# A fused graph and expert network on one core: GpSimd's gathers four steps later from the third graph on, and softplus added to the rows in two operations

## The chip, the cores and the metric

The kernel runs on one core of one Trainium2 chip. The metric is the time of one execution on the device, in microseconds (us). A core has TensorE (PE in the profile; its weight loads are PEld), VectorE (DVE), ScalarE (ACT), GpSimd (POOL) and SyncE (SP), each with its own stream of instructions in order, which wait for one another by semaphores. On the DMA side, SP issues the plain transfers and GpSimd the gathers and scatters by an index.

## The reference, cut to what matters

Eight graphs of 1024 nodes with 128 features, in f32. Four layers, each behind a layer norm and added to x:

```python
x = x + _L0_gnn_ref(_layernorm(x), adj, ...)    # stage A: aggregate, 128->512, RMS norm, silu, 512->128
x = x + _L0_ffn_ref(_layernorm(x), ...)         # stage B: 8 experts, top 2 of them per node
x = x + _L1_gnn_ref(_layernorm(x), adj, ...)    # stage C
x = x + _L1_ffn_ref(_layernorm(x), ...)         # stage D: routed and shared weights, two layers
...
def _L0_ffn_ref(x, ...):
    ...
    for e in range(E):
        h = jax.nn.gelu(jnp.einsum('bsd,dh->bsh', xn, W1[e]) + b1[e], approximate=False)
        y_e = jnp.einsum('bsh,hd->bsd', h, W2[e]) + b2[e]
        y = y + y_e * w_full[..., e, None]
...
def _L1_gnn_ref(x, adj, gamma, beta, W_self, W_neigh):
    ...
    A_norm = s_out[:, :, None] * adj * s_in[:, None, :]
    L = eye[None, :, :] - A_norm
    neighbor = jnp.einsum('bij,bjf->bif', L, xn)
    pre = xn @ W_self + neighbor @ W_neigh
    return jax.nn.softplus(pre)
```

The kernel computes softplus(v) as max(v, 0) + ln(1 + exp(-|v|)).

## The kernel before, in words

The nodes are 64 tiles of 128 (T = 64), 8 tiles (TB) to a graph g = 0 to 7; x stays in SBUF for all of them. Stage A runs over the 64 tiles and sorts each node's normalised row to its two experts in DRAM. Stage B takes the experts' rows in 46 blocks of 512 and writes each block's results to DRAM (expert_out). Its results of graphs 0 to 3 are in one tensor, those of 4 to 7 in a second one, and the first may be read while the second is still being made.

Stages C and D are one software pipeline, written out by hand. All engines walk over the same steps, from 0 to 109; in a step each engine emits, in a fixed order, the pieces of work that are due: `tile(k)` in step s is tile s - k. From step 26 (MAIN) on stage B is over on VectorE, ScalarE and TensorE, and C and D run alone; before that their first pieces ride along with B's last blocks. GpSimd has no part in B, and walks its steps as fast as its waits allow. Semaphores alone couple the engines, so the step is an order on each engine, and not a time.

What a graph g of stage C goes through, with n = 8g its first tile (LATE = 5 is added where g is 2 or more):

- GpSimd gathers the two expert rows of each node, `emit` in `stage_cd_pool`: in step n + i + 5 (LAG_GATHER) two indirect DMAs for tile i (L1014), and with i = 0 first a copy of the graph's indices (L1010), which waits until the buffer's last graph but one has been combined. Graph 4 is the first that needs the whole of B.
- VectorE, `emit_front_dve`, from step n + 12 (+ LATE): with i = 0 and 2 it adds the gathered rows of half a graph to x, eight operations of 128x128 (L1079, "combination"); with i = 1 and 3 it takes the statistics of the half (L1088, L1093); with i = 4 and 5 it normalises (L1101 and L1108; L1108 needs the factors).
- GpSimd makes the factors 1/sqrt(var + eps) of the graph (L998, L1000) in step n + 15 (+ LATE), ahead of the gathers of the same step.
- TensorE: the product with the adjacency (L1187, four matmuls of 128x512 a step) in step n + i + 26, into one PSUM bank per half graph, which VectorE empties with L1055 in step +4 (`MAIN + 4`) before the next half may start; the two products with the layer's weights (L1203, L1204) in `MAIN + 5`.
- Softplus, per half graph (512 columns): ScalarE takes Abs (L1152) and Exp (L1154) in step `MAIN + 9`, last of its work in the step, and Ln (L1158) in `MAIN + 10`; Exp and Ln each load their table first, as the D stage's Relu lies between. VectorE adds max(v, 0) (L1060) in `MAIN + 11` and adds the sum to x (L1065) in `MAIN + 12`, both at the start of its step. Below, "step +10" is `MAIN + 10`, and so on.

Stage D starts at step 39 (D_START): D tile k is tile k, in step 39 + k and those behind it. In its first step VectorE takes its statistics (L1228, L1239) and GpSimd, as its first work of the step, its factor (L1252, L1254); a step later VectorE makes z (L1243), a step later TensorE transposes it (L1296). Then come Relu layers and expert weights that SP loads per tile and VectorE adds to the shared ones (L1235), and at last TensorE's output product (L1302, L1303), which VectorE adds to x (L1224); the next L1302 waits for that.

## Time and profile before

| | |
|---|---|
| runs (three) | 896.05 us median, 896.04 to 899.28 |
| the profiled execution | 893.21 us, of which the span is 891.3 us |
| TensorE busy | 794.5 us, 89% |
| VectorE, ScalarE, GpSimd busy | 635.8, 557.9, 506.6 us (71%, 63%, 57%) |
| the chain that ended last | TensorE 56%, VectorE 14%, GpSimd 13%, issue 9% |
| gathers (L1014) | 128, 145.3 us busy |

The span is what the profile covers, from the first to the last instruction of the execution; the execution's own time is 1.9 us more. Every time in the text is counted from the start of the span. "Idle before" in a row stands in brackets, with what ended it: `[3.46 <-DMA work<-expert_out,work]` is an idle time of 3.46 us that ended when this DMA landed. A row with x8 is eight operations in one. The clock (PEclk) is what TensorE was granted: 1.00 is 2.4 GHz, 0.50 is 1.2 GHz.

### The profile page before, as it was taken

How to read it: one execution, taken by the hardware profiler on the slowest of the kernel's cores; microseconds unless marked ns; L12 is line 12 of the kernel's file. 1: busy time of each engine (PE TensorE's matmuls, PEld its weight loads, DVE VectorE, ACT ScalarE, POOL GpSimd, SP SyncE). 2: the span in 40 equal slices, each digit the busy share in tenths (PEclk: the TensorE clock that was granted, in tenths of full speed). 3: DMA queues.
4: the chain of work that ended last, by engine and by line, in shares of the span. 5: the costliest groups of instructions: out<-in, count | busy, mean ns of one | idle time of the engine just before them, and what ended most of it. 6: DMA issues, size and time to landing. Idle time of an engine off the chain costs nothing.

```text
span 891.3 us, 22490 instructions
## 1 busy us (share of the span) xinstructions
PE 794.5 (89%) x6665; PEld 652.3 (73%) x6665; DVE 635.8 (71%) x2253; ACT 557.9 (63%) x1232; POOL 506.6 (57%) x697
## 2 busy tenths in 40 slices
PE   2999998999789996887998879499999999999987
PEld 2888886888678884655776655278878887887986
DVE  5658888788888776885778985386777767654663
ACT  0747766777567775655776642356767676766674
POOL 2324787888678777485055777787766632111220
PEclk9979999999999999999999999699999999999999
DMA  9713435051418214687888859667777866534453
GB/s 375 297 49 142 183 129 214 28 220 49 193 44 304 78 40 159 186 269 229 243 242 239 235 156 391 238 203 249 247 270 240 275 230 218 186 96 120 133 176 119
DMA packets 107322, 171.40 MB, mean 192 GB/s; under 512 B 10788, under 2 KB 73828, under 8 KB 105668
## 3 DMA queue, kind: packets, MB, share of 16 engines
q1 hardware_dynamic: 99012, 153.18, 51.2%
q0 software_dynamic: 8192, 16.79, 6.1%
q8 instruction: 56, 0.92, 0.4%
q14 instruction: 62, 0.51, 0.2%
HBM read 134.51 MB, written 29.39 MB: 184 GB/s over the span
## 4 chain that ended last, share of the span: by engine, by line
PE 56%; DVE 14%; POOL 13%; issue 9%; ACT 3%; DMA 2%; SPq 1%; DVEq 1%; ACTq 1%; POOLq 0%
PE ps L1289 11%; PE ps L1187 9%; PE ps L1584 6%; PE ps L795 5%; PE ps L811 4%; POOL expert_rows L537 4%; POOL work L1014 4%; PE ps L1606 3%; PE ps L1302 3%; PE ps L1279 3%; PE ps L1594 3%; PE ps L783 2%; PE ps L1600 2%; POOL work L1502 1%; PE ps L1203 1%
## 5 line engine op out<-in xcount | busy, mean ns | idle before, releaser
L1014 POOL DMA_INDIRECT work<-expert_out,work x128 | 145.3, 1135 | 41.0 <-issue 33.1
L537 POOL DMA_INDIRECT expert_rows<-work x128 | 136.4, 1065 | 43.4 <-issue 28.9
L1584 PE MATMUL ps<-work,adjT 128*128 128x129 f32 x1024 | 133.5, 285 | 9.1 <-DVE work L1387 9.1
L1289 PE MATMUL ps<-tables,espace 128*128 128x128 f32 x1024 | 133.1, 276 | 3.4 <-DVE espace L1235 1.8
L1584 PEld LDWEIGHTS ps<-work,adjT 128*128 128x128 f32 x1024 | 124.3, 198 | 9.1 <-issue 9.1
L1187 PE MATMUL ps<-adjT,work 128*128 128x512 f32 x256 | 124.3, 610 | 4.2 <-DVE work L1055 4.2
L1289 PEld LDWEIGHTS ps<-tables,espace 128*128 128x128 f32 x1024 | 124.3, 192 | 4.3 <-issue 2.2
L1252 POOL TENSOR_SCALAR work<-work 128x1 f32<-128x1 f32 x64 | 18.9, 296 | 136.2 <-DVE work L1239 73.2
L823 ACT ACTIVATE adjT<-ps,eb 128x512 f32<-128x512 f32 x92 | 58.2, 684 | 54.6 <-PE ps L795 50.7
L1270 ACT ACTIVATE tables<-ps,btab 128x128 f32<-128x128 f32 x256 | 79.5, 366 | 20.6 <-issue 10.6
L1235 DVE TENSOR_TENSOR espace<-espace,ws 128x512 f32<-128x512 f32 x128 | 82.0, 681 | 10.3 <-DMA espace<-in_wr 10.3
L795 PE MATMUL ps<-adjT,espace 128*128 128x512 f16 x276 | 69.9, 391 | 8.7 <-issue 7.6
L1526 ACT ACTIVATE work<-work 128x512 f32<-128x512 f32 x64 | 40.4, 632 | 57.7 <-DVE work L1442 57.6
L811 PEld LDWEIGHTS ps<-work,adjT 128*128 128x128 f16 x1104 | 65.9, 98 | 12.2 <-issue 2.3
L1594 PE MATMUL ps<-w,work 128*128 128x512 f16 x192 | 54.1, 392 | 21.3 <-DVE work L1442 20.7
L1187 PEld LDWEIGHTS ps<-adjT,work 128*128 128x128 f32 x256 | 44.5, 193 | 38.7 <-issue 38.2
L1606 PE MATMUL ps<-w,work 128*128 128x128 f32 x512 | 68.7, 278 | 2.1 <-DVE x L1451 2.1
L811 PE MATMUL ps<-work,adjT 128*128 128x128 f16 x1104 | 69.5, 220 | 1.1 <-issue 1.1
L1261 ACT COPY espace<-ps 128x128 f32<-128x128 f32 x64 | 16.8, 262 | 80.7 <-PE ps L1296 80.7
L1534 ACT ACTIVATE work<-adjT 128x1024 bf16<-128x1024 f32 x64 | 66.8, 1044 | 0.0
L1606 PEld LDWEIGHTS ps<-w,work 128*128 128x128 f32 x512 | 63.5, 195 | 2.3 <-issue 2.3
L1456 DVE SCALAR_TENSOR_TENSOR work<-work,epsx,ps 128x128 f32<-128x128 f32 (+1 forms) x128 | 38.6, 343 | 36.6 <-PE ps L1584 36.6
(192 smaller groups left out, 1759.0 us busy)
## 6 DMA issues: line engine op xcount, KB each, us to landing
adjT<-in_adjT SPq DMA_DIRECT2D x65, 512.0 KB, 5.6
espace<-in_wr SPq DMA_DIRECT2D x64, 512.0 KB, 4.5
adjT<-in_adjT SPq DMA_DIRECT2D x7, 4096.0 KB, 14.3
adjT<-expert_rows SPq DMA_DIRECT2D x46, 256.0 KB, 3.1
expert_out<-work SPq DMA_DIRECT2D x46, 256.0 KB, 3.5
work<-espace SPq DMA_DIRECT2D x46, 128.0 KB, 3.1
expert_rows<-work SPq DMA_DIRECT2D x18, 256.0 KB, 3.0
espace<-s_out_rows SPq DMA_DIRECT2D x8, 512.0 KB, 6.2
```

The lines of the kernel that those rows point to most:

```text
L537: G.indirect_dma_start(xs_rows, bass.IndirectOffsetOnAxis(slot[:, ring, k, i:i + 1], 0), zhl[:, ring, i, :], None).then_inc(r_scat[phase(t ...
L795: mm = M.matmul(ps[:, 1 + 2 * (t.n % 2) + c, 0:TS], ew1[:, bass.ds(e * 2 + w, 1), c * P:(c + 1) * P].rearrange("p a b -> p (a b)"), zTb[:, ...
L811: mm = M.matmul(ps[:, 5 + t.n % 2, s * D:(s + 1) * D], hhl[:, t.n % 3, a, c * TS + s * P:c * TS + (s + 1) * P], w2t[:, t.n % W2R, k * D:(k ...
L1014: G.indirect_dma_start(yg[:, par, i, k, :], None, y_rows[q], bass.IndirectOffsetOnAxis(places[:, par, i, k:k + 1], 0)).then_inc(c_gath[par ...
L1187: mm = M.matmul(agg, xsC[:, par, m], adjT[:, slot_of(t.g), h * HALF:(h + 1) * HALF, m * P:(m + 1) * P], start=(m == 0), stop=(m == TB - 1))
L1235: V.tensor_tensor(w, w, ws[:, l * HB:(l + 1) * HB], ALU.add).then_inc(d_weff[l], 1)
L1270: ins = S.activation(hD[l][:, t.s % 2, c * P:(c + 1) * P], ps[:, D_H[l], c * P:(c + 1) * P], ACT.Relu, bias=bias)
L1289: mm = M.matmul(ps[:, D_H[l + 1], c * P:(c + 1) * P], wr[:, t.n % WRR, l, k * HE + c * P:k * HE + (c + 1) * P], hD[l][:, t.s % 2, k * P:(k ...
L1534: S.activation(junk_n.rearrange("p (a b) -> p a b", b=P), adjT[:, p, :, i * P:(i + 1) * P], ACT.Identity, accum_out=dout[:, t.n:t.n + 1]). ...
L1584: mm = M.matmul(ps[:, t.s % 2, 0:D + 1], adjT[:, p, i, m * P:(m + 1) * P], xn[:, p * TB + m, :], start=(m == 0), stop=(m == TB - 1))
L1594: M.matmul(bank, aggT[:, t.s % 2, a], w1[:, w], start=(n == 0), stop=False)
L1606: M.matmul(ps[:, 6, 0:D], sT[:, t.s % 2, c * P:(c + 1) * P], w2[:, c, :], start=(c == 0), stop=False)
```

## The change

The gathers of graphs 2 to 7 come at tile(9) instead of tile(5), by the same helper that already delays their other early work. In the softplus, max(v, 0) is added to x directly, in step +10 and behind the wait for Abs (c_exp at 2 half + 1); the logarithm is added to x in step +12, behind the wait for Ln. Both are still one operation of 128x512 each.

```diff
--- before.py
+++ after.py
@@ -883,7 +883,7 @@
         FRONT, MAIN = TB + 4, 3 * TB + 2
         TURN = FRONT + 4
         AHEAD, LATE = 2, 5
-        LAG_GATHER = 5
+        LAG_GATHER, LATE_GATHER = 5, 4
         C_AGG, C_TR, C_O0, C_O1 = 0, 7, 2, 3
         D_TR, D_O, D_H = 7, 1, (4, 5, 6)
         LAG_C = MAIN + 12
@@ -917,13 +917,21 @@
 
             return LATE if g >= AHEAD else 0
 
-        def front_tile(tile, lag):
+        def by_graph(tile, lag, more):
 
             t = tile(lag)
             if t and t.g < AHEAD:
                 return t
-            t = tile(lag + LATE)
+            t = tile(lag + more)
             return t if t and t.g >= AHEAD else None
+
+        def front_tile(tile, lag):
+
+            return by_graph(tile, lag, LATE)
+
+        def gather_tile(tile):
+
+            return by_graph(tile, LAG_GATHER, LATE_GATHER)
 
         def c_transposes_before(step):
 
@@ -998,7 +1006,7 @@
                     G.tensor_scalar(mvC[:, :, 1], mvC[:, :, 1], 1.0 + LN_EPS, LN_EPS * LN_EPS, ALU.mult, ALU.add).then_inc(c_pv, 1)
                     pool.wait_ge(c_pv, t.g + 1)
                     G.tensor_tensor(rsC, mvC[:, :, 1], mhalf[:, 0:TB], ALU.pow).then_inc(c_rs, 1)
-                if t := tile(LAG_GATHER):
+                if t := gather_tile(tile):
                     par, i = t.s // TB, t.s % TB
                     q = phase(t)
                     if t.n == T0S[q]:
@@ -1053,13 +1061,14 @@
                 dve.wait_ge(c_sb[t.g % 2], 16 * (t.g // 2 + 1))
                 at_least(dve, c_pre, t.n - TB + HALF)
                 V.tensor_tensor(aggTs[:, h], ps[:, C_AGG], sB[:, t.g % 2, h * HALF * D:(h + 1) * HALF * D], ALU.mult).then_inc(c_scale, 1)
-            if (t := tile(MAIN + 11)) and t.n % HALF == 0:
+            if (t := tile(MAIN + 10)) and t.n % HALF == 0:
                 half = t.n // HALF
-                h = half % 2
-                dve.wait_ge(c_ln, half + 1)
-                V.scalar_tensor_tensor(soft[:, h], ps[:, C_O0 + h], 0.0, soft[:, h], ALU.max, ALU.add).then_inc(c_sp, 1)
+                dve.wait_ge(c_exp, 2 * half + 1)
+                xg = x[:, t.n:t.n + HALF, :].rearrange("p t d -> p (t d)")
+                V.scalar_tensor_tensor(xg, ps[:, C_O0 + half % 2], 0.0, xg, ALU.max, ALU.add).then_inc(c_sp, 1)
             if (t := tile(MAIN + 12)) and t.n % HALF == 0:
                 half = t.n // HALF
+                dve.wait_ge(c_ln, half + 1)
                 dve.wait_ge(c_sp, half + 1)
                 xg = x[:, t.n:t.n + HALF, :].rearrange("p t d -> p (t d)")
                 V.tensor_tensor(xg, xg, soft[:, half % 2], ALU.add).then_inc(c_x, 1)
```

GpSimd, from the factors of g = 1 (step 23) to D tile 0's factor (step 39). Before, starting with the gathers behind those factors (L998 and L1000 are a graph's factors, L1010 the copy of indices, L1014 the gathers, L1252 a D tile's factor, L1254 its second part):

```order
L1014 DMA work<-expert_out,work 128x128 x4
L998 TENSOR_SCALAR work<-work 128x8
L1000 TENSOR_TENSOR work<-work,mhalf 128x8
L1014 DMA work<-expert_out,work 128x128 x12
L1010 COPY work<-back 128x16
L1014 DMA work<-expert_out,work 128x128 x14
L998 TENSOR_SCALAR work<-work 128x8
L1000 TENSOR_TENSOR work<-work,mhalf 128x8
L1014 DMA work<-expert_out,work 128x128 x2
L1010 COPY work<-back 128x16
L1014 DMA work<-expert_out,work 128x128 x4
L1252 TENSOR_SCALAR work<-work 128x1
```

And now, where the same instructions are L1006 and L1008, L1018, L1022, L1261:

```order
L1006 TENSOR_SCALAR work<-work 128x8
L1008 TENSOR_TENSOR work<-work,mhalf 128x8
L1018 COPY work<-back 128x16
L1022 DMA work<-expert_out,work 128x128 x16
L1018 COPY work<-back 128x16
L1022 DMA work<-expert_out,work 128x128 x6
L1006 TENSOR_SCALAR work<-work 128x8
L1008 TENSOR_TENSOR work<-work,mhalf 128x8
L1022 DMA work<-expert_out,work 128x128 x6
L1261 TENSOR_SCALAR work<-work 128x1
```

The factors of g = 1 had four gathers of g = 2 ahead of them and 12 behind; now all 16 come behind. The factors of g = 2 had 14 gathers of g = 3 ahead of them, and now have 6; from there to D tile 0's factor there were six gathers and a copy, and now are six gathers.

VectorE, steps 96 to 98, where the last half graph's softplus stands among the D stage's work. Before (L1060 and L1065 are the two softplus operations):

```order
L1224 TENSOR_TENSOR x<-x,ps 128x128
L1228 BN_STATS work<-x 128x6
L1235 TENSOR_TENSOR espace<-espace,ws 128x512 x2
L1239 BN_AGGR work<-work 128x2
L1243 TENSOR_SCALAR espace<-x,work 128x128
L1060 SCALAR_TENSOR_TENSOR work<-ps,work 128x512
L1224 TENSOR_TENSOR x<-x,ps 128x128
L1228 BN_STATS work<-x 128x6
L1235 TENSOR_TENSOR espace<-espace,ws 128x512 x2
L1239 BN_AGGR work<-work 128x2
L1243 TENSOR_SCALAR espace<-x,work 128x128
L1065 TENSOR_TENSOR x<-x,work 128x512
```

And now (L1068 and L1074; the others' numbers are 9 higher):

```order
L1068 SCALAR_TENSOR_TENSOR x<-ps,x 128x512
L1233 TENSOR_TENSOR x<-x,ps 128x128
L1237 BN_STATS work<-x 128x6
L1244 TENSOR_TENSOR espace<-espace,ws 128x512 x2
L1248 BN_AGGR work<-work 128x2
L1252 TENSOR_SCALAR espace<-x,work 128x128
L1233 TENSOR_TENSOR x<-x,ps 128x128
L1237 BN_STATS work<-x 128x6
L1244 TENSOR_TENSOR espace<-espace,ws 128x512 x2
L1248 BN_AGGR work<-work 128x2
L1252 TENSOR_SCALAR espace<-x,work 128x128
L1074 TENSOR_TENSOR x<-x,work 128x512
```

The first operation has moved one step up, ahead of the previous step's L1224, and waits for c_exp; Ln (c_ln) is awaited by the second one, which stays where it was.

## Rows read from the trace of the kernel before

**Rows 1.** Busy time by stages: window, us, busy (count) per engine, PEclk, DMA share, GB/s
```profile
560.00:570.00 10.00, 1.08 (x6) 0.60 (x4) 2.99 (x12) 4.86 (x12) 7.78 (x9) 0.67 0.95 345
570.00:580.00 10.00, 6.30 (x17) 3.55 (x18) 5.78 (x17) 2.94 (x6) 8.32 (x12) 0.64 0.32 91
...
600.00:700.00 100.00, 100.00 (x671) 80.69 (x670) 70.66 (x237) 68.70 (x188) 69.32 (x87) 1.00 0.76 248
```

**Rows 2.** Timeline of GpSimd, 523 to 572 us: start, duration, instruction, idle before
```profile
523.61 0.97 POOL L998 TENSOR_SCALAR work<-work 128x8 f32<-128x8 f32 x1 [1.28 <-DVE work L1093]
...
526.52 1.23 POOL L1014 DMA_INDIRECT work<-expert_out,work  x1 [0.19 <-issue]
...
531.15 0.95 POOL L1014 DMA_INDIRECT work<-expert_out,work  x1 [0.30 <-issue]
...
541.16 0.95 POOL L1014 DMA_INDIRECT work<-expert_out,work  x1 [0.31 <-issue]
...
543.11 0.97 POOL L1014 DMA_INDIRECT work<-expert_out,work  x1 [0.79 <-POOL work L1010]
...
560.75 0.20 POOL L998 TENSOR_SCALAR work<-work 128x8 f32<-128x8 f32 x1
...
562.90 1.07 POOL L1014 DMA_INDIRECT work<-expert_out,work  x1 [0.19 <-issue]
...
571.16 0.25 POOL L1252 TENSOR_SCALAR work<-work 128x1 f32<-128x1 f32 x1
```

**Rows 3.** Timeline of VectorE, 537 to 586 us
```profile
537.43 2.35 DVE L1079 SCALAR_TENSOR_TENSOR x<-work,gw,x 128x128 f32<-128x128 f32 x8 [3.46 <-DMA work<-expert_out,work]
...
546.72 2.33 DVE L1079 SCALAR_TENSOR_TENSOR x<-work,gw,x 128x128 f32<-128x128 f32 x8 [1.70 <-DMA work<-expert_out,work]
...
550.21 0.38 DVE L1093 BATCH_NORM_AGGREGATE work<-work 128x2 f32<-128x6 f32 x4
...
562.81 2.24 DVE L1108 SCALAR_TENSOR_TENSOR work<-work,lng 128x128 f32<-128x128 f32 x8 [8.01 <-POOL work L1000]
...
572.11 0.40 DVE L1243 TENSOR_SCALAR espace<-x,work 128x128 f32<-128x128 f32 x1 [6.01 <-POOL work L1254]
...
578.14 0.68 DVE L1055 TENSOR_TENSOR work<-ps,espace 128x512 f32<-128x512 f32 x1
...
583.45 2.31 DVE L1079 SCALAR_TENSOR_TENSOR x<-work,gw,x 128x128 f32<-128x128 f32 x8
```

**Rows 4.** Timeline of TensorE, 554 to 581 us
```profile
554.35 1.96 PE L1187 MATMUL ps<-adjT,work 128*128 128x512 f32 x4 [1.60 <-DVE work L1055]
...
572.56 0.48 PE L1296 MATMUL ps<-ident,espace 128*128 128x128 f32 x1 [11.49 <-DVE espace L1243]
...
578.96 1.96 PE L1187 MATMUL ps<-adjT,work 128*128 128x512 f32 x4 [1.14 <-DVE work L1055]
```

**Rows 5.** Line L1060: what ended VectorE's idle time before it (us, times)
```profile
  ACT work L1158: 69.7, 15
```

**Rows 6.** Timeline of VectorE in the tail
```profile
831.18 0.29 DVE L1224 TENSOR_TENSOR x<-x,ps 128x128 f32<-128x128 f32 x1 [1.34 <-PE ps L1303]
...
838.19 0.69 DVE L1060 SCALAR_TENSOR_TENSOR work<-ps,work 128x512 f32<-128x512 f32 x1 [4.46 <-ACT work L1158]
```

**Rows 7.** Timeline of TensorE in the tail
```profile
839.23 0.68 PE L1302 MATMUL ps<-wo,tables 128*128 128x128 f32 x4 [1.25 <-DVE x L1224]
...
855.61 0.68 PE L1302 MATMUL ps<-wo,tables 128*128 128x128 f32 x4 [1.25 <-DVE x L1224]
```

**Rows 8.** Timeline of ScalarE in the tail: Abs and Ln
```profile
831.96 0.60 ACT L1152 ACTIVATE work<-ps 128x512 f32<-128x512 f32 x1
...
837.53 0.63 ACT L1158 ACTIVATE work<-work 128x512 f32<-128x512 f32 x1
```

**Rows 9.** Line L1014, the gathers: durations in ns (min/median/max), and time to landing
```profile
L1014 POOL DMA_INDIRECT work<-expert_out,work x128: 942/1064/2392, 454.4 to 716.0; - x128
...
DMA to landing us min/median/max: 2.6/4.9/5.6
```

## The prediction

> **What bounds the kernel now.** I read the busy time by stages first, then the chain of waits, then the timelines of four engines where TensorE is not full. From 600 to 700 us TensorE is busy for the whole 100 us at full clock; from 560 to 570 it is busy for 1.08 us of 10, and its clock is 0.67 there and 0.64 in the next ten [rows 1]. The change can give time only where TensorE idles: at the turn from the expert stage to the last stages (530 to 580 us), and behind about 834 us, where the graph products run out.
>
> At the turn GpSimd is the long pole. The reader should see in its timeline an almost unbroken row of gathers from 526.52 us on, one every 1.25 us (eight from 531.15 to 541.16), in which three things stand that others need: the layer-norm factors of the third graph (g = 2) at 560.75, and the first token tile's factors of the last stage (D tile 0) at 571.16 [rows 2]. VectorE has the statistics of g = 2 ready at 550.59 (550.21 + 0.38), yet starts the line L1108, which needs the factors, at 562.81, after 8.01 us of idling; it idles 6.01 us more until L1243, which needs D tile 0's factors, at 572.11 [rows 3]. TensorE waits for that L1243: 11.49 us, until 572.56 [rows 4]. The order puts 14 gathers of g = 3 (steps 29 to 35) ahead of the factors of step 36, and four gathers of g = 4 (steps 37 and 38) ahead of D tile 0 (step 39).
>
> **The gathers, part by part.** Nothing is removed; the gathers of g = 2 to 7 come four steps later, one tile (two gathers) a step, each graph's copy of indices with its first tile.
>
> 1. Ahead of the factors of g = 1 (start 523.61, ended by 526.3) stood a copy and four gathers of g = 2. They go behind. They cost nothing there, since GpSimd still waited 1.28 us for VectorE [rows 2]; it now waits some 7.3 us (1.28 + 4 x 1.25 + 1.0 for the copy, item 3), also at no cost.
> 2. Behind those factors, before D tile 0, stood 12 gathers of g = 2, a copy, 14 of g = 3, the factors of g = 2, two gathers, a copy, four gathers: 32 gathers and two copies. Now: copy, 16, copy, 6, factors, 6: 28 gathers and two copies. Four fewer, 4 x 1.25 = 5.0 us.
> 3. The price is a later g = 2. A copy delays the next gather by 1.0 us (541.16 + 0.95 to 543.11 [rows 2]). The first gather starts at 527.5 instead of 526.52, and the last at 541.16 + 1.0 + 5.0 = 547.15, 6.0 later. Today VectorE's second combination waits for that last gather and starts at 546.72, 5.56 us after its issue; it now starts at 552.7. From there to the statistics' end are 3.87 us today (to 550.59) [rows 3]; the softplus operation that comes ahead of them in step 36 adds about 0.6. They end at 557.2 instead of 550.6.
> 4. GpSimd finishes the six gathers of g = 3 at 549.1 + 5 x 1.25 + 0.95 = 556.3, so it waits 1.1 us more, until 557.4. The factors take to 559.55 (562.90 less 560.75 is 2.15 [rows 2]), the six gathers behind them 7.2 us, to 566.75. D tile 0's factors start at 566.8 instead of 571.16: **4.35 us earlier**. VectorE is ready for them: behind the statistics come L1101 (eight operations of the shape of L1108's, so 2.2), L1055 and L1065 (0.65 each), and L1108 from 560.7 to 562.9; D tile 0's statistics end 1.1 us behind it, as today (565.05 to 572.11 - 6.01 = 566.1).
> 5. TensorE today stops 1.60 us at L1055 of step 38 and goes on at 554.35 [rows 4]. L1055 now follows the late statistics: it ends at about 560.0, and TensorE's three steps behind it (6.7 us, 554.35 to 572.56 - 11.49 = 561.07) end at 566.9. They fit ahead of the new L1243 at 567.8. The one stall of 11.5 us becomes two, of about 5 and 1.4 us.
> 6. In step 42 TensorE waits for VectorE anyway (1.14 us at 578.96, until the L1055 of 578.14 is done [rows 3, 4]). So the 4.35 us carry over, whatever the clock in between is: the slow clock costs TensorE time there, but the wait behind takes it up. I count 0 for the clock; the bound is a further 1.1 us, the length of that wait.
> 7. The copy for g = 4 moves from step 37 to step 41 and sits there between D factors: 1.0 us late for steps 42 to 44. TensorE uses a tile's z a step after VectorE makes it, so I count 0 (bound 1.0). The gathers of g = 7 now end at step 72, where TensorE is full; 0.
>
> **Softplus.** Per half graph VectorE still does two operations of 128x512. Before, max(x, 0) of the product was added to the logarithm in step +11, behind the wait for Ln, and the sum to x in step +12. Now max(x, 0) goes to x in step +10, behind the wait for Abs, and Ln is awaited in step +12. The wait for Ln is 69.7 us in 15 of the 16 halves [rows 5]. While TensorE is full, that idling costs nothing, and taking it away gives nothing. In the tail it does cost: L1060 starts at 838.19 after 4.46 us, the D stage's addition L1224 stands behind it, and TensorE waits 1.25 us for L1224 at 839.23 and again at 855.61 [rows 6, 7]. Abs ended at 832.56, Ln only at 838.16 [rows 8]. With the new order VectorE waits in step +10 from 829.84 (831.18 - 1.34 [rows 6]) to 832.56, so that this step's L1224 starts at 833.2 instead of 831.18; the next one, which stood behind L1060 until 838.8, is then no longer held, and in step +12 Ln is long done: **2 x 1.25 = 2.5 us**. Bounds: 0, if ScalarE, busy throughout with its two table loads, ends last anyway; 3.5, if what follows it moves up too.
>
> **The sum** is 4.35 + 2.5 = 6.85 us. The profiled execution took 893.21 us (span 891.3), so it would take 886.4. Its time is 2.84 below the median of the runs, 896.05; against that I forecast 896.05 - 6.85 = **889.2 us**.
>
> At one place a rule speaks against this. Gathers took 942 ns at least, 1064 in the median and 2392 at most [rows 9]; the one that starts 0.09 us behind L1108 took 1.07 us [rows 2, 3], 0.12 more than one alone. I take that row. The Trainium skill (SBUF — State Buffer, Who interferes with whom) says that a VectorE instruction with two SBUF inputs contends with a GpSimd one that reads SBUF, and that the second one is blocked until the first ends. By that rule the gathers of steps 36 to 38 could lose up to the 2.2 us that the eight L1108 take.
>
> **Rivals.**
> - Only the turn gives (12%). For it: ScalarE's chain in the tail has two table loads per half. Against it: TensorE's 1.25 us are put down to L1224, not to ScalarE. 896.05 - 4.35 = 891.7.
> - The port (5%). Gathers beside VectorE's two-input operations take up to 2.39 us, as the slowest one did, and D tile 0 comes 2.2 us later: 891.4. Against it: the 1.07 us above. This is the page's rule.
> - Late data (6%). The second half of g = 3 is now gathered in steps 37 to 40, the last issued at about 572, and VectorE combines it in step 43, at 583.45 - 4.35 = 579.1 [rows 3]. Landing takes 4.9 us in the median and 5.6 at most [rows 9], so about 1.5 us are left. If the gather takes 10 us there, the turn's gain is gone: 893.5.
> - **Slower** (7%): the wait for Abs. It stands in step +10 ahead of L1224, the D statistics and L1243. Abs is ScalarE's last work of step +9. If VectorE stands so long there that GpSimd's factors and then z come late for TensorE, some 14 of the 16 halves pay. It decides from 0.5 us a half (14 x 0.5 = 7.0 eats the 6.85). At 1 us: 896.05 - 4.35 + 14 = 905.7. Against it: the wait for Ln was longer, and TensorE stayed full.
> - That the change doesn't do what it says is excluded for the order: the built program shows both moves. It can be masked only in time, as in these rivals.
>
> **How the numbers follow.** 70% for the forecast, whose own range is 886.4 to 891.7: the low end adds the clock's 1.1, the tail's further 1.0 and the 0.65 between item 2's 5.0 and item 4's 4.35; the high end has no tail gain. The range adds some 0.4 below for the spread of medians (the three runs lie 3.24 apart), and above it takes in the first two rivals and most of late data: 886.0 to 893.0. About 0.5% (4.5 us) is what a measurement of this kernel can tell from no change. The forecast counts as faster; the first two rivals lie at the bound (4.35 and 4.65 us), so half of their 17% goes to no change, with the 6% of late data and 2% of the forecast: same 0.16, faster 0.77, slower 0.07.
>
> **What the profile would show.** Right: between the factors of g = 1 and D tile 0's, 28 gathers; the factors of g = 2 at about 557.4 and D tile 0's at 566.8; TensorE stalls of about 5 us at 555 and under 2 at 567; L1068's waits short and for Abs, none on Ln in the tail; no TensorE wait on L1233 (the old L1224) there. Wrong: the second combination of g = 2 long after 553, a wait on gathers in step 43, TensorE gaps between 600 and 825, or the tail's gaps back under ScalarE's name.

## The result, and the profile after

The changed kernel takes 891.37 us (median of four runs, 890.48 to 892.16) beside 896.43 for the kernel before (four runs, 896.04 to 899.28): ratio 0.9936, interval 0.9912 to 0.9961, 5.06 us less. Run again later with more runs on both sides it took 891.29 (twelve, 889.29 to 893.95) beside 894.20 (seventeen, 891.17 to 899.14): ratio 0.9969 [0.9951, 0.9987], 2.9 us less. The forecast was 889.2 (6.85 less), its range 886.0 to 893.0. The direction and the range held. The gain is smaller than forecast, and one step of the working was wrong. In the later and larger set it is 0.3%, less than the 0.5% that the prediction wanted for telling a change from none, though that set's interval stays below no change.

The profiled execution took 890.67 us (span 888.8). Stages A and B, which the change hardly touches, differ by up to 5 us from profile to profile: the factors of g = 1 start anywhere between 523.6 and 528.6 us in the twelve profiles of this study. So I compare from that start, called **a**, on: 523.61 before [rows 2], 525.31 after. The marks are D0 (GpSimd starts D tile 0's factor), b and c (TensorE starts the adjacency product of step 42 and of step 46), w92 and w94 (the second product with the stage C weights in steps 92 and 94), and the end, which is the start of TensorE's last product.

| kernel | a to D0 | a to b | b to c | a to c | c to w92 | w92 to w94 | w94 to end |
|---|---|---|---|---|---|---|---|
| before | 47.55 | 55.35 | 20.28 | 75.63 | 235.37 | 8.81 | 44.30 |
| after | 43.86 | 51.67 | 21.96 | 73.63 | 235.43 | 7.64 | 43.18 |
| after, second profile | 43.98 | 51.78 | 21.97 | 73.75 | 235.31 | 7.65 | 43.70 |

The change gives 3.68 us up to step 42, gives 1.68 of it back between steps 42 and 46, and gains 1.17 and 1.12 in the tail: -3.68 + 1.68 + 0.06 - 1.17 - 1.12 = -4.23 us by this pair of traces (-3.70 with the second profile). The spans differ by 2.5 only, as this profile's a is 1.70 later.

**The turn.** Timeline of GpSimd after the change, the answer to [rows 2]:

```profile
525.31 0.97 POOL L1006 TENSOR_SCALAR work<-work 128x8 f32<-128x8 f32 x1 [7.66 <-DVE work L1102]
...
530.47 2.06 POOL L1022 DMA_INDIRECT work<-expert_out,work  x1 [0.31 <-issue]
...
551.17 0.97 POOL L1022 DMA_INDIRECT work<-expert_out,work  x1 [0.78 <-POOL work L1018]
...
559.17 0.24 POOL L1006 TENSOR_SCALAR work<-work 128x8 f32<-128x8 f32 x1 [0.49 <-DVE work L1102]
...
561.37 1.07 POOL L1022 DMA_INDIRECT work<-expert_out,work  x1 [0.19 <-issue]
562.75 1.00 POOL L1022 DMA_INDIRECT work<-expert_out,work  x1 [0.30 <-issue]
564.05 1.27 POOL L1022 DMA_INDIRECT work<-expert_out,work  x1 [0.30 <-issue]
...
569.17 0.25 POOL L1261 TENSOR_SCALAR work<-work 128x1 f32<-128x1 f32 x1
```

GpSimd now waits 7.66 us ahead of the factors of g = 1 (forecast: some 7.3), and it costs nothing. The gathers of g = 2 and the first six of g = 3 follow; the last one starts at 557.74. The factors of g = 2 start at 559.17, six gathers follow, and D tile 0's factor starts at 569.17. Less the 1.70 by which a is later, these are 557.47 and 567.47; forecast were 557.4 and 566.8. VectorE, the answer to [rows 3]:

```profile
545.06 2.33 DVE L1088 SCALAR_TENSOR_TENSOR x<-work,gw,x 128x128 f32<-128x128 f32 x8 [9.39 <-DMA work<-expert_out,work]
...
554.74 2.33 DVE L1088 SCALAR_TENSOR_TENSOR x<-work,gw,x 128x128 f32<-128x128 f32 x8 [5.46 <-DMA work<-expert_out,work]
...
558.59 0.38 DVE L1102 BATCH_NORM_AGGREGATE work<-work 128x2 f32<-128x6 f32 x4
...
562.31 2.19 DVE L1117 SCALAR_TENSOR_TENSOR work<-work,lng 128x128 f32<-128x128 f32 x8
...
570.12 0.40 DVE L1252 TENSOR_SCALAR espace<-x,work 128x128 f32<-128x128 f32 x1 [1.41 <-POOL work L1263]
...
576.15 0.68 DVE L1063 TENSOR_TENSOR work<-ps,espace 128x512 f32<-128x512 f32 x1
```

VectorE waits 9.39 and 5.46 us for the late gathers of g = 2, and its statistics end at 558.97 (558.59 + 0.38), just ahead of the factors. The 8.01 us wait for the factors is gone, since the order now makes VectorE late instead. L1252 waits 1.41 us for D tile 0's factor instead of 6.01.

TensorE, the answer to [rows 4]:

```profile
548.13 1.96 PE L1196 MATMUL ps<-adjT,work 128*128 128x512 f32 x4 [3.00 <-DVE work L1063]
...
561.95 3.75 PE L1196 MATMUL ps<-adjT,work 128*128 128x512 f32 x4 [4.93 <-DVE work L1063]
...
576.98 3.44 PE L1196 MATMUL ps<-adjT,work 128*128 128x512 f32 x4 [2.60 <-DVE work L1063]
...
580.90 0.61 PE L1288 MATMUL ps<-espace,wi 128*128 128x128 f32 x4
...
598.94 1.93 PE L1196 MATMUL ps<-adjT,work 128*128 128x512 f32 x4
```

From the adjacency product of step 34 on, TensorE's stalls were 0.43, 1.60, 11.49 and 1.14 us, 14.66 together. They are now 3.00, 4.93 and 2.60, 10.53 together, and all three end with L1063, VectorE's emptying of the PSUM bank. The products of steps 38 and 42 (561.95 and 576.98) run at half clock, the second one but for its first 0.3 us: 3.75 and 3.44 us for the four matmuls that took 1.96 at 548.13. Before, the product of step 42 took 1.96 [rows 4]. The mark c is the product at 598.94 (598.94 - 525.31 = 73.63); before it is the second of these (the first, like 580.90, is the first D product behind step 42's):

```profile
581.20 0.61 PE L1279 MATMUL ps<-espace,wi 128*128 128x128 f32 x4
...
599.24 1.93 PE L1187 MATMUL ps<-adjT,work 128*128 128x512 f32 x4
```

The clock by windows, before and then after:

```profile
574.00:576.00 2.00, 2.00 (x3) 0.70 (x3) 0.43 (x2) 0.00 (x0) 1.71 (x4) 0.50 0.27 70
576.00:578.00 2.00, 1.83 (x10) 1.34 (x8) 1.97 (x8) 0.14 (x1) 1.69 (x2) 0.72 0.25 25
578.00:580.00 2.00, 1.04 (x3) 0.59 (x4) 2.00 (x5) 0.66 (x3) 1.70 (x4) 1.00 0.82 297
```

```profile
574.00:576.00 2.00, 0.33 (x1) 0.14 (x1) 1.97 (x8) 0.80 (x3) 1.69 (x2) 1.00 0.89 252
576.00:578.00 2.00, 1.02 (x2) 0.63 (x3) 2.00 (x5) 0.00 (x0) 1.37 (x4) 0.82 0.41 100
577.00:577.20 0.20, 0.20 (x1) 0.20 (x2) 0.20 (x1) 0.00 (x0) 0.20 (x2) 1.00 0.23 62
577.20:577.40 0.20, 0.20 (x1) 0.04 (x1) 0.20 (x2) 0.00 (x0) 0.20 (x1) 0.74 0.01 0
578.00:580.00 2.00, 2.00 (x3) 0.66 (x2) 1.85 (x13) 0.00 (x0) 1.41 (x2) 0.50 0.86 258
600.00:700.00 100.00, 100.00 (x673) 80.85 (x672) 71.75 (x238) 68.87 (x187) 64.87 (x85) 1.00 0.75 248
```

Before, the clock was at half from the long stall until about 577 and back at full when step 42's product began. After, it is still at full in the idle stretch from 574.38 (574.05 + 0.33) to 576.98, and falls at about 577.3, 0.3 us into step 42's product, of which the rest runs at half. It is back at full at about 580.7. From the start of this product to the D product behind it TensorE takes 3.92 us (576.98 to 580.90), where it took 2.24 before (578.96 to 581.20). The difference is the whole 1.68. From 600 to 700 TensorE is full in both [rows 1].

**The tail.** VectorE and TensorE after the change, the answers to [rows 6, 7]:

```profile
832.35 0.69 DVE L1068 SCALAR_TENSOR_TENSOR x<-ps,x 128x512 f32<-128x512 f32 x1 [2.75 <-ACT work L1161]
...
837.95 0.69 DVE L1074 TENSOR_TENSOR x<-x,work 128x512 f32<-128x512 f32 x1 [0.59 <-ACT work L1167]
```

```profile
837.57 0.61 PE L1311 MATMUL ps<-wo,tables 128*128 128x128 f32 x4
...
848.40 0.68 PE L1311 MATMUL ps<-wo,tables 128*128 128x128 f32 x4 [0.28 <-DVE x L1233]
...
850.11 0.68 PE L1288 MATMUL ps<-espace,wi 128*128 128x128 f32 x4 [0.96 <-ACT tables L1279]
```

L1068 waits 2.75 us for Abs (L1161) and L1074 waits 0.59 for Ln (L1167), where L1060 waited 4.46. L1311 at 837.57 no longer waits at all (1.25 before), and later waits are 0.28 for L1233 at 848.40, and 0.96 and 0.50 on ScalarE's L1279 at 850.11 and 853.76. Over the whole kernel, what ended VectorE's idle time before the two softplus operations and before the combination (us, times):

```profile
  ACT work L1161: 36.6, 14
```

```profile
  ACT work L1167: 1.6, 2
```

```profile
  DMA work<-expert_out,work: 14.8, 2
```

The 69.7 us of waiting for Ln [rows 5] are now 36.6 us for Abs in 14 of the 16 halves, and 1.6 for Ln. The combinations wait for gathers twice only, both times for g = 2; so the combination in step 43 does not wait.

### The profile page after: what moved, and what is told of

Read it like the earlier page. It is cut to its first block, busy times and chain, and to the rows that moved or that the text cites. A ratio compares the mean times of both kernels' runs of the same rounds, so it can differ in the third digit from the quotient of the medians.

```text
span 888.8 us, 22506 instructions
## 1 busy us (share of the span) xinstructions
PE 798.5 (90%) x6665; PEld 654.2 (74%) x6665; DVE 637.7 (72%) x2253; ACT 558.7 (63%) x1232; POOL 499.4 (56%) x697
## 4 chain that ended last, share of the span: by engine, by line
PE 57%; DVE 15%; POOL 12%; issue 8%; DMA 3%; ACT 2%; SPq 1%; DVEq 1%; ACTq 1%; POOLq 0%
PE ps L1298 12%; PE ps L1196 9%; PE ps L1593 6%; PE ps L795 5%; PE ps L811 4%; POOL expert_rows L537 4%; PE ps L1615 3%; PE ps L1288 3%; PE ps L1311 3%; POOL work L1022 3%; PE ps L1603 3%; PE ps L783 2%; PE ps L1609 2%; POOL work L1511 1%; PE ps L1212 1%
## 5 line engine op out<-in xcount | busy, mean ns | idle before, releaser
L1022 POOL DMA_INDIRECT work<-expert_out,work x128 | 143.3, 1120 | 40.8 <-issue 33.7
L1196 PE MATMUL ps<-adjT,work 128*128 128x512 f32 x256 | 126.2, 618 | 11.6 <-DVE work L1063 11.6
L1279 ACT ACTIVATE tables<-ps,btab 128x128 f32<-128x128 f32 x256 | 79.7, 366 | 20.5 <-issue 11.6
L1261 POOL TENSOR_SCALAR work<-work 128x1 f32<-128x1 f32 x64 | 17.1, 268 | 129.5 <-DVE work L1248 97.0
L1244 DVE TENSOR_TENSOR espace<-espace,ws 128x512 f32<-128x512 f32 x128 | 82.0, 681 | 10.3 <-DMA espace<-in_wr 10.2
```

Source lines behind the costliest of these rows:

```text
L1022: G.indirect_dma_start(yg[:, par, i, k, :], None, y_rows[q], bass.IndirectOffsetOnAxis(places[:, par, i, k:k + 1], 0)).then_inc(c_gath[par ...
L1196: mm = M.matmul(agg, xsC[:, par, m], adjT[:, slot_of(t.g), h * HALF:(h + 1) * HALF, m * P:(m + 1) * P], start=(m == 0), stop=(m == TB - 1))
L1244: V.tensor_tensor(w, w, ws[:, l * HB:(l + 1) * HB], ALU.add).then_inc(d_weff[l], 1)
L1279: ins = S.activation(hD[l][:, t.s % 2, c * P:(c + 1) * P], ps[:, D_H[l], c * P:(c + 1) * P], ACT.Relu, bias=bias)
```

## The experiments

The theories at the start: **(A)** the two edits are worth what their own places in the trace show, and add up, and the missing time is the clock that falls a second time between steps 38 and 42; **(B)** rivals to it: the delay of b to c is DMA or VectorE work that has moved there; the tail's gain comes from where the operation stands and not from which wait it has; the waits for Abs cost something in the full stretch; late data costs something behind step 43.

The medians, with n runs each, and the trace's distances (w94 to end depends on whether the last tiles' weights arrive in time; see the last section), are in the table below. Rows with the same median for the kernel before were run together; between such groups only the differences from the kernel before are compared.

| kernel | median (n) | before | ratio [95%] | a to D0 | a to b | b to c | c to w92 | w92 to w94 |
|---|---|---|---|---|---|---|---|---|
| e1 gathers only | 892.47 (12) | 894.73 | 0.9982 [0.9961, 1.0004] | 43.83 | 51.63 | 21.79 | 235.38 | 8.82 |
| e2 softplus only | 893.44 (12) | 894.73 | 0.9993 [0.9978, 1.0008] | 47.55 | 55.35 | 20.25 | 235.42 | 7.64 |
| e3 late from g = 3 | 885.14 (6) | 894.73 | 0.9903 [0.9873, 0.9933] | 38.64 | 46.44 | 23.10 | 235.31 | 7.64 |
| e4 fill of 4.04 us | 888.76 (6) | 894.73 | 0.9939 [0.9918, 0.9959] | 43.80 | 52.71 | 20.17 | 235.4 | 7.64 |
| e5 fill of 2.10 us | 890.15 (12) | 894.65 | 0.9953 [0.9932, 0.9973] | 43.86 | 51.65 | 20.25 | 235.4 | 7.64 |
| e6 e3 with e5's fill | 883.62 (6) | 894.65 | 0.9871 [0.984, 0.9903] | 37.75 | 45.54 | 20.24 | 235.3 | 7.63 |
| e7 six steps late | 896.33 (10) | 894.65 | 1.0019 [0.9997, 1.0042] | 43.89 | 51.69 | 21.76 | 239.13 | 7.65 |
| e8 max(v, 0) in step +11 | 887.70 (6) | 894.65 | 0.9925 [0.9893, 0.9958] | 43.80 | 51.60 | 21.94 | 235.29 | 7.64 |
| e9 the change again | 891.29 (12) | 894.20 | 0.9969 [0.9951, 0.9987] | 43.98 | 51.78 | 21.97 | 235.31 | 7.65 |
| e10 factor ahead | 879.80 (6) | 894.20 | 0.9832 [0.9803, 0.9861] | 35.02 | 42.83 | 20.25 | 235.3 | 7.6 |

**e1, the gathers alone.** The changed kernel with the old softplus:

```diff
-            if (t := tile(MAIN + 10)) and t.n % HALF == 0:
+            if (t := tile(MAIN + 11)) and t.n % HALF == 0:
...
-                dve.wait_ge(c_exp, 2 * half + 1)
-                xg = x[:, t.n:t.n + HALF, :].rearrange("p t d -> p (t d)")
-                V.scalar_tensor_tensor(xg, ps[:, C_O0 + half % 2], 0.0, xg, ALU.max, ALU.add).then_inc(c_sp, 1)
+                h = half % 2
+                dve.wait_ge(c_ln, half + 1)
+                V.scalar_tensor_tensor(soft[:, h], ps[:, C_O0 + h], 0.0, soft[:, h], ALU.max, ALU.add).then_inc(c_sp, 1)
```

> The change's gathers alone, the softplus as before. My sum says that the turn gives 3.7 us at GpSimd in the changed kernel's trace and loses 1.7 again to TensorE's second stretch at half clock (step 42), so 2 us in the profile: about 2 to 3.5 us under the kernel before, with the tail's two waits of 1.25 us on the D stage's addition still there. Rival (the whole measured 5.1 us is the gathers', and the softplus gives nothing): 5 us under the kernel before.

**e2, the softplus alone.** The kernel before with the softplus part of the change's diff and nothing else.

> The change's softplus alone, the gathers as before. If the waits on VectorE's addition in the tail are what it takes away, 2 to 2.5 us under the kernel before, GpSimd's turn as before (D tile 0's factors 47.5 us behind those of the second graph), and TensorE's idle time behind 830 us smaller by the two 1.25 us. Rival (ScalarE ends last in the tail anyway): 0 to 0.5 us. Rival (VectorE's wait for Abs ahead of the D work costs in the full stretch): TensorE gaps between 600 and 825 us, and slower.

The edits add up, stage by stage. e1 has the turn of the changed kernel (a to b 51.63, b to c 21.79) and the tail of the kernel before (8.82); e2 has it the other way about (55.35, 20.25, 7.64). So b to c is longer by the gathers' move and not by the softplus. By the trace e1 gains 3.72 - 1.51 = 2.2 us up to step 46, and its medians differ by 2.3, though their interval reaches no change. e2's 1.3 us less is inconclusive by time and short of the 2 to 2.5 expected; its trace shows 1.17 us in one place, and a TensorE that no longer waits for VectorE's addition there. In the tail of e2:

```profile
849.41 1.13 PE L1290 MATMUL ps<-tables,espace 128*128 128x128 f32 x8 [1.07 <-ACT tables L1271]
...
853.34 0.68 PE L1280 MATMUL ps<-espace,wi 128*128 128x128 f32 x4 [0.96 <-ACT tables L1271]
```

All of TensorE's waits from 830 to 880 us are ScalarE's now. That is why the second of the two 1.25 us gaps [rows 7] gave less than the first one.

**e3, only g = 3 to 7 late.** In the changed kernel, g = 2 is gathered at its old place:

```diff
-        LAG_GATHER, LATE_GATHER = 5, 4
+        LAG_GATHER, LATE_GATHER, FIRST_LATE = 5, 4, 3
...
-            return by_graph(tile, LAG_GATHER, LATE_GATHER)
+            t = tile(LAG_GATHER)
+            if t and t.g < FIRST_LATE:
+                return t
+            t = tile(LAG_GATHER + LATE_GATHER)
+            return t if t and t.g >= FIRST_LATE else None
```

> As the changed kernel, but the gathers of the third graph (g = 2) stay at their old place, and only those of g = 3 to 7 come four steps later. My theory of the shortfall is that the late gathers of g = 2 are the price of the change: its statistics come 6 us later and hold up the bank of the product and the factors. Then D tile 0's factors come about 6.5 us earlier than in the changed kernel, relative to the factors of g = 1, and the time is 5 to 7 us under it (884 to 887). Rival (the DMA engines, full from 532 to 568 us, bound the turn next): 0 to 2 us under it, with waits on DMA on TensorE or VectorE between 560 and 585 us.

GpSimd's and TensorE's timelines of e3:

```profile
552.64 0.24 POOL L1010 TENSOR_SCALAR work<-work 128x8 f32<-128x8 f32 x1 [0.49 <-DVE work L1106]
...
562.61 0.25 POOL L1265 TENSOR_SCALAR work<-work 128x1 f32<-128x1 f32 x1
```

```profile
570.41 3.75 PE L1200 MATMUL ps<-adjT,work 128*128 128x512 f32 x4 [2.60 <-DVE work L1067]
...
576.91 1.88 PE L1200 MATMUL ps<-adjT,work 128*128 128x512 f32 x4
```

D tile 0's factor comes 38.64 us behind a, 5.2 us ahead of the changed kernel's and 8.9 ahead of the kernel before; I had expected 6.5 and got 5.2. The late gathers of g = 2 are a price that the change pays for nothing: VectorE's statistics of g = 2 wait for them, and GpSimd's factors for these. The median is 9.6 us below the kernel before, the change's 2.9 (e9). But b to c is 23.10 here: TensorE again idles 2.60 us ahead of step 42's product, which then takes 3.75; step 43's at 576.91 takes 1.88 again.

**e4 and e5, the clock.** The changed kernel, with spare matmuls ahead of step 42's adjacency product, into columns of the D stage's output bank that nobody reads. They are added work, and the outputs stay what they were.

```diff
+        WARM = {16: 6}
...
+                if t.n in WARM:
+                    for _ in range(WARM[t.n]):
+                        M.matmul(ps[:, D_O, D:4 * D], ident[:], w2[:, 0:3].rearrange("p c d -> p (c d)"), start=True, stop=True)
```

> As the changed kernel, with six more matmuls of 128x384 on TensorE in step 42, ahead of its wait, into unused columns of a bank; nobody reads them. They fill about 2 us of the 2.6 us in which TensorE idles there. If the fall of the clock behind that idle time costs the 1.7 us, the first L1187 of step 42 (3.44 us for four at half clock) takes 1.9 and the time is 1.5 to 2 us under the changed kernel. Rival (what follows waits for VectorE or GpSimd anyway, as the prediction said): the same time within 0.5 us, and the new gap elsewhere.

Each of these f32 matmuls ran as two, so six took 4.04 us, more than the gap of 2.60 holds: a to b is 52.71, 1.04 more than in the changed kernel. Behind it b to c was 20.17. That confirms the cause and leaves its price open, so e5 has `WARM = {16: 3}`. (By the trace e4 gains 0.75 us on the change up to step 46, and e5 1.73; the medians, 6.0 and 4.5 us below the kernel before, stand the other way round. They can't rank kernels that are 1 us apart.)

> As e4_clock_kept_42, with three extra matmuls instead of six. In e4 the six ran as twelve and took 4.04 us, 1.3 us longer than the idle time that they were to fill. Three take 2.0 us. From the factors of g = 1 to the adjacency product of step 46 there were 73.6 us in the changed kernel and 72.9 in e4; if the clock's fall is the 1.7 us, now 71.9, and no L1187 of step 42 at half clock. Rival: 73.6 again, because VectorE or GpSimd ends last.

TensorE in e5, around step 42:

```profile
574.00 2.10 PE L1193 MATMUL ps<-w,ident 128*128 128x384 f32 x6
576.75 1.96 PE L1200 MATMUL ps<-adjT,work 128*128 128x512 f32 x4 [0.66 <-DVE work L1064]
```

The fill ends at 576.10, TensorE idles 0.66 us, and the product runs at full clock in 1.96 us. b to c is 20.25, as before, and a to c 71.90: 1.73 less than in the changed kernel. The same VectorE and DMA work stands in that stretch, so the rivals of B for it fall. The medians (4.5 us below the kernel before, and 2.9 in e9) point the same way, but the intervals of the ratios overlap; the size rests on the trace.

**e6, e3 with the fill** (`WARM = {16: 3}`).

> As e3_late_from_fourth, with the three extra matmuls in step 42. In e3 the steps 42 to 46 took 23.1 us at first half the clock, against 20.3 in the kernel before: 2.8 us. If both effects are what I take them for, they add: 2.5 to 2.8 us under e3 (about 882.5). Rival: not under e3 by more than 0.5 us.

TensorE in e6, around step 42:

```profile
569.39 2.10 PE L1197 MATMUL ps<-w,ident 128*128 128x384 f32 x6
572.15 1.95 PE L1204 MATMUL ps<-adjT,work 128*128 128x512 f32 x4 [0.66 <-DVE work L1068]
```

a to c is 65.78 instead of e3's 69.54. Of these 3.76 us, 2.86 are b to c (20.24 for 23.10), what the second fall of the clock had cost. The other 0.9 come before the fill: D0 is 37.75 behind a and not 38.64, and the first three gathers behind a, which stand beside VectorE's work, took 1.13, 0.94 and 1.53 us here, and 1.64, 2.26 and 0.94 in e3. So a part of the 1.3 us by which e3 missed the 6.5 expected was probably that meeting. The medians, 9.6 and 11.0 us below the kernel before, differ by 1.4, less than the 2.5 to 2.8 expected: the size rests on the trace here too.

**e7, gathers six steps late** (`LATE_GATHER = 6`), where data should come late:

> As the changed kernel, with the gathers six steps later instead of four. The statistics of g = 2 hold the factors as they do now, so D tile 0's factors come no earlier (43.9 us behind those of g = 1, within 0.5). The gathers of the second half of a graph now end one step before their combination: VectorE waits for the DMA in five graphs, some 4 to 5 us each, and the time is 4 to 15 us above the changed kernel. Rival (GpSimd runs so far ahead that two more steps cost nothing): the same time.

What ended VectorE's idle time before the combination in e7 (us, times), and one of the waits:

```profile
  DMA work<-expert_out,work: 37.0, 7
```

```profile
630.13 2.31 DVE L1088 SCALAR_TENSOR_TENSOR x<-work,gw,x 128x128 f32<-128x128 f32 x8 [4.57 <-DMA work<-expert_out,work]
```

The combinations wait for gathers seven times, 37.0 us together, twice for g = 2 and five times later, for instance 4.57 us at 630.13. c to w92 grows from 235.31 to 239.13, and the median is 1.7 us above the kernel before, where the change's is 2.9 below (e9). a to D0 is unchanged (43.89), since GpSimd, now with fewer gathers ahead of the factors of g = 2, waited 5.56 us for their statistics, which came no earlier. At four steps the same wait does not occur once behind g = 2. So the slack in step 43 was there, as forecast, and two further steps use it up.

**e8, max(v, 0) with the wait for Abs, but in step +11:**

```diff
-            if (t := tile(MAIN + 10)) and t.n % HALF == 0:
+            if (t := tile(MAIN + 11)) and t.n % HALF == 0:
```

> As the changed kernel, but max(x, 0) is added in step +11 as before the change, still behind the wait for Abs alone. If VectorE's waits for Abs (36.6 us in 14 halves) cost nothing, the time stays within 1 us, they all but vanish, and the tail keeps the gain, since it comes from not waiting for Ln. Rival (the earlier step is what helps, by freeing the PSUM bank): the tail's two waits of 1.25 us come back, or TensorE waits for the bank.

Nothing ended an idle time before L1068 in e8, against 36.6 us in the changed kernel, and yet every stage up to w94 is the same within 0.15 (73.54 and 73.63 to c, 235.29 and 235.43, 7.64 and 7.64). So the waits for Abs cost nothing, and the tail's gain comes from no longer waiting for Ln, wherever the operation stands. That is what the trace shows. The median doesn't stay within the 1 us expected: it is 7.0 us below the kernel before, where the change's is 2.9 below. The profiled execution took 890.32 us, the second slowest of e8's six, and shows no part of the pipeline that is shorter, except that the wait for weights at the very end (1.56 us) was absent in it. The rest of the difference stays open.

**e9, the change again,** beside e10 and with more runs of the kernel before:

> The changed kernel once more, for a median beside the runs of the kernel before on one chip, and for a second profile of it. By the stages of the traces the change gives 2.0 us at the turn and 2.1 to 2.3 in the tail: 4.1 to 4.3 us under the kernel before. If the measured 5.1 us is the true size, a part of it must lie in a stage that both profiles show alike. From the factors of g = 1 to the product of step 46 again 73.6 us, with step 42 at half clock.

**e10, a better version:** e6 in which GpSimd makes the factor of each D tile a step earlier, ahead of the gathers of the step:

```diff
+            def gathers(tile):
...
-                emit_d_pool(pool, d_tile(step))
...
+                emit_d_pool(pool, d_tile(step + 1))
+                gathers(at_step(step, T))
```

> As e6_late_from_fourth_fill, and in each step GpSimd makes the next step's D factor ahead of the step's gathers. D tile 0's factor then has two gathers less ahead of it: 2.5 us earlier at the turn, and the time 2 to 2.5 us under e6 (about 881). Rival (the gathers, one step later against D, come too late for the second half's combination, as in e7): waits of VectorE on the DMA in several graphs, and no gain or a loss.

GpSimd (the factors of g = 2 and D tile 0's) and TensorE in e10:

```profile
551.68 0.24 POOL L1011 TENSOR_SCALAR work<-work 128x8 f32<-128x8 f32 x1 [0.56 <-DVE work L1110]
...
559.14 0.25 POOL L1272 TENSOR_SCALAR work<-work 128x1 f32<-128x1 f32 x1
```

```profile
554.45 1.96 PE L1207 MATMUL ps<-adjT,work 128*128 128x512 f32 x4 [1.19 <-DVE work L1071]
...
561.50 0.33 PE L1316 MATMUL ps<-ident,espace 128*128 128x128 f32 x1 [0.32 <-DVE espace L1263]
...
564.71 2.10 PE L1200 MATMUL ps<-w,ident 128*128 128x384 f32 x6
```

It takes 879.80 us (877.47 to 882.44): 1.7% less than the kernel before, and 11.5 us less than the change. D tile 0's factor comes 7.46 us behind the factors of g = 2 instead of 10.00, and TensorE's largest stall at the turn behind 550 us is 1.19. a to c is 63.08, 2.70 less than in e6. Its step 42 no longer waits at all; whether the fill is still needed there was not tried.

## Why the prediction was right and wrong

- **What bounds the kernel: right.** The time changed only at the turn and in the tail; c to w92, the full stretch, is 235.3 to 235.4 in all kernels but e7. e1 and e2 show the two parts separate and adding up.
- **Items 1 to 3, right.** The waits for the gathers of g = 2 came where they were forecast. The second combination started at 554.74, less 1.70 is 553.04, forecast 552.7.
- **Item 4, right in its mechanism, its term 0.67 us too large:** D tile 0's factor came 3.69 us earlier and not 4.35. The factors of g = 2 were on time (557.47 for 557.4). The miss stands behind them: the six gathers took 569.17 - 561.37 = 7.80 us instead of 7.2, as the first three took 1.07, 1.00 and 1.27 (most take 0.95), the last of them beside VectorE's eight L1117, and the factors 2.20 for 2.15. A second gather was slowed: the one at 530.47 took 2.06 us beside VectorE's eight L1117. The second combination came 0.34 us later than forecast, the slowed gather being a part of it, and the factors only 0.07: from that combination to the statistics' end VectorE took 4.23 us (554.74 to 558.97), where the forecast had some 4.5.
- **Item 5, half right.** TensorE's stall at step 38 was about 5 us (4.93), but the second one, of 1.4 us at 567, did not come. I had costed the three steps behind the first stall at full clock, 6.7 us. They ran at half clock at first (3.75 us for the first product), and ended at 571.0, half a microsecond behind z (570.52).
- **Item 6 is the step that failed: "I count 0 for the clock".** The work that TensorE had between z and the end of its step 41 ran at half clock before the change, and filled 5.26 us of the 6.40 between 572.56 and 578.96 (572.56 to 577.55 + 0.27):

```profile
572.83 3.62 PE L1187 MATMUL ps<-adjT,work 128*128 128x512 f32 x4
...
577.55 0.27 PE L1296 MATMUL ps<-ident,espace 128*128 128x128 f32 x1
```

  A wait of 1.14 was left, and the clock was back at full. That slow work was what kept the wait short. After the change the clock was back at full from about 567 on, so the same kind of work took less (571.03 to 574.38, 3.35 us), the wait grew to 2.60, and behind it the clock fell again, for most of step 42's product and what follows. No wait stands there to take that up. I had taken the slow clock as time that a wait absorbs, and not asked what the clock does once the wait is longer. It cost 1.68 us (e5: 1.73; in e3, 2.86 from b to c). My bound of 1.1 us was for a further gain; for a loss by the clock the prediction had no term at all.
- **Item 7, right.** No wait in steps 42 to 46 on the copy of g = 4: with the clock kept, e5 has b to c as before.
- **Softplus, right in its mechanism.** The first gap is gone whole: 1.17 of 1.25 in every kernel with the edit. The second gave less, since ScalarE ends last there: its waits are 0.96 and 0.50 behind 850 us. From w94 to the end the change gained 1.12, of which 0.21 is a shorter wait for weights at the end, so that the tail gave 2.1 of 2.5 in this pair. In the second profile it gave 1.4 by the same count: TensorE's first wait for ScalarE in this stretch is 0.25 us in the first profile (at 847.00) and 1.08 in the second, and what sets it is not known.
- **The rivals.** Only the turn: against it stand the traces of e1 and e2 (w92 to w94 is 8.82 without the softplus edit and 7.64 with it); e2's time alone, whose interval takes in no change, doesn't exclude it. The port: of the 2.2 us at most 0.5 occurred, in the first three gathers ahead of D tile 0's factors. Late data: does not occur at four steps, does at six (e7). The wait for Abs: 36.6 us of waits that cost nothing (e8).

The sum: 6.85 forecast, 4.23 found. The missing 2.62 are 0.67 (item 4), 1.68 (item 6), 0.06 (the full stretch) and 0.21 (the tail; 0.42 but for the shorter wait for weights, which was luck, as the change does nothing to it). That the first runs gave 5.06, nearer to the forecast than this, is the spread of the runs and not the working: the later ones gave 2.9.

## What to carry to other kernels

Where an in-order engine serves several consumers, look at what stands ahead of each small result that others wait for. Here delaying bulk transfers helped, delaying those of the graph that the small result itself needs cost 5.2 us (e3), and putting the small result ahead of the bulk of its own step gave another 2.7 (e10). When a stall is shortened or split, follow TensorE's clock through what is left: work at half clock that seemed to be hidden by a wait may be what keeps the clock up for the work behind. A cheap test is a few spare matmuls in the gap that is left. Whether a gap will bring the clock down could not be read from its length alone here, as the next section shows.

## What the runs showed of the hardware

- **A second fall of the clock.** Six kernels idle 2.60 us ahead of step 42's product (the changed kernel and its repeat, e1, e3, e7, e8), and in all six the product runs wholly or for the most part at half clock, in 3.44 to 3.75 us instead of 1.96. With 2.10 us of spare matmuls in the gap the clock stayed up (e5, e6). The length of the idle time alone doesn't decide it. Ahead of step 34's product, 3.00 us in the changed kernel and its repeat and 3.04 in e8 left that product at 1.96, but 2.96 to 3.07 us in e1, e4 and e7 brought 2.59 to 3.18, and 3.12 us in e5 3.42. Ahead of step 38's product in e3, 2.29 us brought 3.49. The one of e5:

```profile
548.03 3.42 PE L1200 MATMUL ps<-adjT,work 128*128 128x512 f32 x4 [3.12 <-DVE work L1064]
```

  In step 34 it cost nothing, since the wait in step 38 took it up: a to b is 51.6 to 51.8 us with and without it (e4's longer fill left out). What decides stays open. The Trainium skill (TensorE: Matmul & The Clock Gate, HAM oscillation — how this bites in real kernels) tells of this pattern: short bursts with waits between them, each burst starting slow. The trace agrees at steps 38 and 42 of the changed kernel, with 3.75 and 3.44 us, and not behind the wait of 3.00 us at 548.13.
- **Gathers beside two-input VectorE work.** The second gather of g = 2 took 2.05 to 2.06 us beside the eight L1117 in all seven kernels that have it there (0.95 alone), 1.1 more, while the eight took 2.18 as always. It ended 0.81 us behind the last of them. At the other such place (L1117 at 562.31) three gathers took 1.07, 1.00 and 1.27. The kernel before has one that ran wholly beside its eight L1108 (527.84 to 530.02) and wasn't slowed, and the one behind it was (529.31, 1.54 us):

```profile
528.06 0.94 POOL L1014 DMA_INDIRECT work<-expert_out,work  x1 [0.30 <-issue]
```

  The rule of the Trainium skill that the prediction quotes (SBUF — State Buffer, Who interferes with whom) fits the gather of 2.06 us, and would ask for more than these rows show at the two other places; what tells them apart was not tried.
- **Matmuls of 128x384 in f32** were split in two by the program: three of them are six in e5's row, 2.10 us.
- **A wait at the very end.** TensorE waits for L1244 and that for a weight transfer of the last tiles: 1.77 us before, 1.56 after, 0.93 in e1, and not at all in e2 and e8. It comes and goes between kernels with the same order in that place, and makes part of the spread of the medians; its cause stays open.
